# GpSimd's gathers and scatters in engine loops, and the node stage's rows through half tiles

**Profiler page.** How to read it: one execution, slowest core, us unless ns; L and a number is a source line. 1 busy time by engine, 2 the same in 40 slices (tenths; PEclk the granted TensorE clock), 3 DMA queues, 4 the chain that set the end, 5 groups by cost and what they waited for, 6 DMA issues and landing times. The chain is left out here.

```text
span 3816.9 us, 54440 instructions
## 1 busy us (share of the span) xinstructions
PE 2588.9 (68%) x13712; PEld 1790.3 (47%) x13712; DVE 2520.4 (66%) x4680; ACT 1667.7 (44%) x3862; POOL 2203.4 (58%) x2149
## 2 busy tenths in 40 slices
PE   2766882245554467687789858699979998999000
PEld 2666651122222355566545446566656665666000
DVE  5888541388888644366668866577756665788653
ACT  2444332134333200156567711266646665777221
POOL 3777777677777477300067700366654543776676
PEclk9777655577777666688789968899989999999555
DMA  4888402132222233356573224566645554443211
GB/s 102 225 215 221 136 6 63 40 72 69 67 67 67 59 77 79 68 130 138 114 162 93 64 55 104 125 167 173 173 140 151 141 148 117 108 117 96 55 47 30
DMA packets 901959, 408.75 MB, mean 107 GB/s; under 512 B 644319, under 2 KB 824021, under 8 KB 901856
## 3 DMA queue, kind: packets, MB, share of 16 engines
q1 hardware_dynamic: 837868, 379.90, 38.7%
q0 software_dynamic: 64000, 27.78, 3.8%
HBM read 256.36 MB, written 182.59 MB: 115 GB/s over the span
## 5 line engine op out<-in xcount | busy, mean ns | idle before, releaser
L1212 POOL DMA_INDIRECT g_W<-d,pos x400 | 445.7, 1114 | 565.6 <-DMA g_W<-s 456.9
L895 POOL DMA_INDIRECT at_W<-in_x,at_idx x400 | 446.2, 1115 | 118.9 <-issue 111.2
L3210 POOL DMA_INDIRECT rows<-d,pos x200 | 212.4, 1062 | 409.8 <-DMA rows<-s 347.6
L484 POOL DMA_INDIRECT where<-mg_stage_v,mg_stage_i x200 | 238.4, 1192 | 72.0 <-issue 55.9
L960 PE MATMUL at_pA<-ident,at_W 128*128 128x128 f32 x200 | 44.7, 363 | 337.6 <-DMA at_W<-in_x,at_idx 336.9
L1212 POOL DMA_INDIRECT ou_W<-d,pos x200 | 212.2, 1061 | 99.2 <-issue 55.7
L1212 POOL DMA_INDIRECT me_W<-d,pos x200 | 206.3, 1031 | 99.3 <-issue 60.7
L2909 POOL DMA_INDIRECT out<-ou_F,put x200 | 203.6, 1018 | 84.0 <-issue 60.7
L499 POOL DMA_INDIRECT mg_stage_v<-where,mg_stage_i x200 | 206.8, 1034 | 71.8 <-issue 54.9
L960 PEld LDWEIGHTS at_pA<-ident,at_W 128*128 128x128 f32 x200 | 28.7, 180 | 346.2 <-DMA at_W<-in_x,at_idx 288.8
L601 PE MATMUL mg_pXT<-ident,mg_z 128*128 128x128 f32 x388 | 83.3, 354 | 115.2 <-DVE mg_z L762 112.4
(11 more groups left out here) (549 smaller groups left out, 8433.6 us busy)
## 6 DMA issues: line engine op xcount, KB each, us to landing
mg_x<-in_x SPq DMA_DIRECT2D x97, 256.0 KB
x<-mg_z SPq DMA_DIRECT2D x97, 256.0 KB, 5.5
x1T<-mg_zt SPq DMA_DIRECT2D x97, 256.0 KB
at_V<-mlp SPq DMA_DIRECT2D x100, 128.0 KB
s<-g_HS SPq DMA_DIRECT2D x50, 256.0 KB, 2.5
d<-g_HD SPq DMA_DIRECT2D x50, 256.0 KB, 3.5
g_W<-s SPq DMA_DIRECT2D x50, 256.0 KB
g_D<-d SPq DMA_DIRECT2D x50, 256.0 KB
```

Of the source, the lines that this page charges most:

```text
L484: gp.indirect_dma_start(out=k.where, out_offset=bass.IndirectOffsetOnAxis(ap=stage_i[b][:, t:t + 1], axis=0), in_=stage_v[b][:, t:t + 1], ...
L895: gp.indirect_dma_start(out=W[w][b][:, (2 * t + h) * C:(2 * t + h + 1) * C], out_offset=None, in_=a["x"], in_offset=bass.IndirectOffsetOnA ...
L1212: nc.gpsimd.indirect_dma_start(out=slot(w, b, t), out_offset=None, in_=table, in_offset=bass.IndirectOffsetOnAxis(ap=k.pos[:, c:c + 1], ax ...
L3210: nc.gpsimd.indirect_dma_start(out=k.rows[:, c * C:c * C + C], out_offset=None, in_=k.d2, in_offset=bass.IndirectOffsetOnAxis(ap=k.pos[:, ...
```

**Timings so far.**

| | before |
|---|---|
| time, median of 3 runs | 3837.8 us (3821.8 to 3839.57) |
| profiled execution, its own time | 3818.7 us |
| profiled execution, span | 3816.9 us |
| PE busy | 2588.9 us (68%) |
| DVE busy | 2520.4 us (66%) |
| ACT busy | 1667.7 us (44%) |
| POOL busy | 2203.4 us (58%) |
| granted TensorE clock, mean | 0.785 |
| GpSimd's transfers, mean stage | from 1306.9 to 1572.9 us of the span |
| GpSimd's transfers, node stage | from 1921.5 to 2195.0 us |
| GpSimd's gathers, output stage | from 3233.8 to 3517.8 us |
| GpSimd's scatters, output stage | from 3542.1 to 3805.4 us |

**Computes.**

```python
edge_index = jnp.stack([src, dst])
x = _layernorm(x + _L0_gnn_ref(...))                  # edge attention over src, dst
x = _layernorm(x + _L1_gnn_ref(x, W_l, W_r, b, gamma, beta, edge_index))   # mean of neighbours, batch norm, L2 norm
x = _layernorm(x + _L2_gnn_ref(x, src, dst, W, b))    # one-head attention
x = _layernorm(x + _L3_gnn_ref(x, edge_index, W1, b1, W2, b2, W3, b3))     # three graph convolutions, softmax

# the mean layer
summed = segment_sum(x[src], dst); deg = segment_sum(ones, dst)
h = (summed / maximum(deg, 1)) @ W_l + x @ W_r + b
h = relu(batch_norm(h)); out = h / norm(h)
# a convolution
h = x @ W.T
out = segment_sum(h[src] * norm[:, None], dst) + b    # with self loops
```

**Change tried.** In the mean stage, the convolutions and the output, GpSimd's unrolled gathers (and the output's scatters) become engine loops. An index column can't be addressed by a loop variable there, so each step's 8 columns are first copied into a small tile by GpSimd. In the node stage the rows no longer land in `k.rows` at once: they land in two half tiles `V`, GpSimd gathers into these, and copies them on to `k.rows`; SyncE issues the landings between the lanes' loads and stores, and VectorE's dot products are spread over the loop as three per two pairs instead of four.

```diff
-def gather_rows(nc, pool, k, table, slot, landed, got, bound, q):
-
-    w = q % 2
-    for b in range(2):
-        pool.wait_ge(landed[w][b], ring_count(q, w, 16))
-        for t in range(CT):
-            c = (2 * q + b) * CT + t
-            nc.gpsimd.indirect_dma_start(out=slot(w, b, t), out_offset=None, in_=table,
-                                         in_offset=bass.IndirectOffsetOnAxis(ap=k.pos[:, c:c + 1], axis=0),
-                                         bounds_check=bound, oob_is_err=False).then_inc(got[w][b], 16)
+def stage_columns(nc, cols, w, columns, staged, q):
+
+    nc.gpsimd.tensor_copy(cols[w][:, :], columns[:, bass.ds(2 * CT * q, 2 * CT)]).then_inc(staged, 1)
+
+
+def gather_rows(nc, pool, cols, passed, table, slot, landed, got, bound, q, w, b):
+
+    pool.wait_ge(landed[w][b], ring_count(q, w, 16))
+    pool.sem_inc(passed, 1)
+    for t in range(CT):
+        c = b * CT + t
+        nc.gpsimd.indirect_dma_start(out=slot(w, b, t), out_offset=None, in_=table,
+                                     in_offset=bass.IndirectOffsetOnAxis(ap=cols[w][:, c:c + 1], axis=0),
+                                     bounds_check=bound, oob_is_err=False).then_inc(got[w][b], 16)
+
+
+def gather_loop(nc, pool, k, cols, staged, passed, table, slot, landed, got, bound):
+
+    def step(q, w, more=True):
+        pool.wait_ge(staged, q + 1)
+        gather_rows(nc, pool, cols, passed, table, slot, landed, got, bound, q, w, 0)
+        if more:
+            if not isinstance(q, int) or q >= 1:
+                for b in range(2):
+                    pool.wait_ge(got[1 - w][b], ring_count(q - 1, 1 - w, 16 * CT))
+            stage_columns(nc, cols, 1 - w, k.pos, staged, q + 1)
+        gather_rows(nc, pool, cols, passed, table, slot, landed, got, bound, q, w, 1)
+
+    stage_columns(nc, cols, 0, k.pos, staged, 0)
+    step(0, 0)
+    with pool.Fori(0, ITERS // 2 - 1) as j:
+        step(2 * j + 1, 1)
+        step(2 * j + 2, 0)
+    step(ITERS - 2, 1)
+    step(ITERS - 1, 0, more=False)
...
 def output_stage(nc, k, out):
...
-                for q in range(ITERS):
-                    gather(q)
+                gather_loop(nc, pool, k, cols, staged, passed, k.d5, lambda w, b, t: ends(W[w][b])[:, t, 0, :],
+                            landed, got, in_tables)
+                stage_columns(nc, ways, 0, k.put, sent, 0)
                 beside.stored(pool)
-                for q in range(ITERS):
-                    scatter(q)
+                scatter(0, 0)
+                with pool.Fori(0, ITERS // 2 - 1) as j:
+                    scatter(2 * j + 1, 1)
+                    scatter(2 * j + 2, 0)
+                scatter(ITERS - 2, 1)
+                scatter(ITERS - 1, 0)
...
 def dense_stage(nc, k, out):
...
-        W = [g.sb(f"W{w}", [P, G * C]) for w in range(2)]
-        landed = [g.sem(f"landed{n}") for n in range(ITERS // PIECE)]
+        W = g.sb("W", [P, G * C])
+        V = [g.sb(f"V{h}", [P, CT * C]) for h in range(2)]
+        cols = [g.sb(f"cols{w}", [P, G], I32) for w in range(2)]
...
+                def keep(q, h):
+                    pool.wait_ge(got[h], 16 * CT * q + 16 * CT)
+                    nc.gpsimd.tensor_copy(k.rows[:, bass.ds(q * (G * C) + h * CT * C, CT * C)], V[h][:, :])\
+                        .then_inc(kept[h], 1)
+
+                def gather(q, w, h):
+                    pool.wait_ge(landed[h], 16 * q + 16)
+                    pool.sem_inc(passed, 1)
+                    for t in range(CT):
                         nc.gpsimd.indirect_dma_start(
-                            out=k.rows[:, c * C:c * C + C], out_offset=None, in_=k.d2,
-                            in_offset=bass.IndirectOffsetOnAxis(ap=k.pos[:, c:c + 1], axis=0),
-                            bounds_check=bound, oob_is_err=False).then_inc(got[q % 2], 16)
+                            out=V[h][:, t * C:t * C + C], out_offset=None, in_=k.d2,
+                            in_offset=bass.IndirectOffsetOnAxis(ap=cols[w][:, h * CT + t:h * CT + t + 1], axis=0),
+                            bounds_check=bound, oob_is_err=False).then_inc(got[h], 16)
+                        if t == 1:
+                            if h == 1:
+                                keep(q, 0)
+                            elif not isinstance(q, int) or q >= 1:
+                                keep(q - 1, 1)
...
             @block.sync
             def _(sp):
-                def land(n):
-                    for q in range(PIECE * n, PIECE * n + PIECE):
-                        sp.dma_start(groups(k.rows[:, q * G * C:(q + 1) * G * C], G), one(by_pair(k.s2), q))\
-                            .then_inc(landed[n], 16)
+                def land(q):
+                    for h in range(2):
+                        if not isinstance(q, int) or q >= 1:
+                            sp.wait_ge(kept[h], q)
+                        sp.dma_start(groups(V[h][:, :], CT), one(by_chunk(k.s2), 2 * q + h)).then_inc(landed[h], 16)
...
-                for i in range(4):
-                    load(i, i % 2)
-                    land(i)
-                land(4)
+                land(0)
+                load(0, 0)
+                load(1, 1)
+                land(1)
+                land(2)
+                load(2, 0)
+                load(3, 1)
                 with sp.Fori(0, pairs // 2 - 2) as j:
-                    load(2 * j + 4, 0)
-                    store(2 * j)
-                    load(2 * j + 5, 1)
-                    store(2 * j + 1)
+                    for w in range(2):
+                        land(4 * j + (2 * w + 3))
+                        land(4 * j + (2 * w + 4))
+                        load(2 * j + (w + 4), w)
+                        store(2 * j + w)
+                land(ITERS - 2)
+                land(ITERS - 1)
                 load(pairs - 1, 0)
...
                 with dve.Fori(0, trips) as j:
                     step(2 * j + 3, 2 * j + 2, 2 * j + 1, 1)
-                    dots(4 * j + 1, 1)
-                    dots(4 * j + 2, 0)
+                    dots(3 * j + 1)
                     step(2 * j + 4, 2 * j + 3, 2 * j + 2, 0)
-                    dots(4 * j + 3, 1)
-                    dots(4 * j + 4, 0)
+                    dots(3 * j + 2)
+                    dots(3 * j + 3)
...
-                for q in range(4 * trips + 1, ITERS):
-                    dots(q, q % 2)
+                for q in range(3 * trips + 1, ITERS):
+                    dots(q)
```

More of the change, by code:

```diff
@@ L1600, in mean_stage @@
                                        for n in ("landed", "got", "d1_in", "agg_out"))
+        cols = pairs("cols", [P, 2 * CT], I32); staged = g.sem("staged"); passed = g.sem("passed")
         e = {n: g.sem(n) for n in ("starts", "turned", "summed", "back", "mean", "masked", "gram")}
@@ L1606, in _ @@
                 bound = pool.to_reg(EP - 1)
-                for q in range(ITERS):
-                    gather_rows(nc, pool, k, k.d1, lambda w, b, t: W[w][b][:, t * C:t * C + C], landed, got, bound, q)
+                gather_loop(nc, pool, k, cols, staged, passed, k.d1, lambda w, b, t: W[w][b][:, t * C:t * C + C],
+                            landed, got, bound)
             @block.sync
@@ L2385, in _ @@
                 bound = pool.to_reg(EP - 1)
-                for q in range(ITERS):
-                    gather_rows(nc, pool, k, k.d3, lambda w, b, t: ends(W[w][b])[:, t, 0, :], landed, got, bound, q)
+                gather_loop(nc, pool, k, cols, staged, passed, k.d3, lambda w, b, t: ends(W[w][b])[:, t, 0, :],
+                            landed, got, bound)
             @block.sync
@@ L2628, in _ @@
                 bound = pool.to_reg(EP - 1)
-                for q in range(ITERS):
-                    gather_rows(nc, pool, k, k.d4, lambda w, b, t: W[w][b][:, t * H:t * H + H], landed, got, bound, q)
+                gather_loop(nc, pool, k, cols, staged, passed, k.d4, lambda w, b, t: W[w][b][:, t * H:t * H + H],
+                            landed, got, bound)
             @block.sync
@@ L2885, in output_stage @@
         G3 = g.sb("G3", [P, NT * C])
+        cols = pairs("cols", [P, 2 * CT], I32); ways = pairs("ways", [P, 2 * CT], I32)
+        staged = g.sem("staged"); sent = g.sem("sent"); passed = g.sem("passed")
         pA = [g.ps(f"pA{b}", [P, CE]) for b in range(2)]
@@ L2898, in _, with scatter @@
                 in_tables, in_out = pool.to_reg(EP - 1), pool.to_reg(N - 1)
[L2900 to L2904, removed]
+                def scatter(q, w):
+                    pool.wait_ge(sent, q + 1)
                     for b in range(2):
                         pool.wait_ge(e["norm"], last_of(q, b))
+                        pool.sem_inc(passed, 1)
                         for t in range(CT):
-                            c = (2 * q + b) * CT + t
+                            c = b * CT + t
                             nc.gpsimd.indirect_dma_start(
-                                out=out, out_offset=bass.IndirectOffsetOnAxis(ap=k.put[:, c:c + 1], axis=0),
```

(99 more changed lines are left out.)

**Forecast.** GpSimd's pace was taken to set the mean stage, the final scatters and, after the change, the node stage. Terms +70 (node) +9 (mean) +9 (scatters) +2 = 90 us, less some slack, gave 3915 us, range 3860 to 3965.

**Outcome.** Change in run time: +2.2%.

| | before | after |
|---|---|---|
| time, median of 10 runs | 3832.78 us (3803.75 to 3850.39) | 3913.85 us (3897.49 to 3932.7) |
| ratio of the times | | 1.0216, 95% interval 1.018 to 1.0251 |
| span of the profiled execution | 3816.9 us | 3914.7 us |
| POOL busy | 2203.4 us (58%) | 2293.3 us (59%) |
| mean granted TensorE clock | 0.785 | 0.776 |

What follows compares the result with a forecast made beforehand.

Steps and rivals of the forecast that it cites:

- the loops outside the node stage: Mean stage, scatters and output: loop overhead there entered the sum as +9, +9 and +2 us.
- slack that it couldn't name: Whole kernel: an unsized deduction from the 90 us sum, for slack the prediction did not see.
- the strongest way that it saw to a faster kernel: Reload hides wholly, node stage 10 us shorter, loops cost nothing: about 3815 us; chance of faster 0.04.
- A GpSimd step of 12 to 14 us, 13 in the middle: Node stage: a step of 8 gathers, 10.9 us before, takes 12 to 14 us through half-tile reloads.
- The last lane load at about 2228 us, the stage's end near 2290: Node stage: last lane load behind 24 steps, about 2228 instead of 2149; end near 2290 instead of 2221.
- The node stage about 70 us longer: Node stage: ends near 2290 instead of 2221, about 70 us longer, carrying the sum.
- 8 to 10 us in the mean stage for loops: Mean stage: column copy and semaphores add 0.3 to 0.4 us per step of 8, times 25.
- As much in the scatters: Final scatters: the loop adds as much as in the mean stage, 8 to 10 us.
- 0 to 5 us in the output's gathers: Output's gathers: little idle GpSimd time there, so the loop costs 0 to 5 us.
- No gain from the loop form per transfer: GpSimd transfers: looped `at` gathers take 1.12 us with the same 0.30 us issue, so looping saves nothing each.

**Why the prediction was right.**

It gave 3915 us with a range of 3860 to 3965, and 3913.85 us was measured. The main cause of the loss is the one it named. In the node stage the lanes' loads and stores stand in SyncE's queue behind the landings of the attention's rows, which wait for GpSimd; SyncE waited 244.1 us there for GpSimd's copies. So two GpSimd steps (a step is eight gathers with their copies) of 13.0 us each (326.1 us from the first gather to the last, for 25 steps) became the period of a lane pair, 26.3 us instead of 18.3, and the stage took 386.5 instead of 311.1 us. With three row steps per two pairs in SyncE's loop instead of four, and GpSimd's work unchanged, the period fell to 20.2 us and the stage to 335.1 us in the traced execution, and the kernel to 3877.49 us in the median. With GpSimd copying each half tile twice the stage grew to 409.3 us. With the node stage as before and all other loops kept, the kernel took 3833.07 us, ratio 1.0004 (0.9978 to 1.003) to the kernel before.

That the forecast came within 2 us is partly luck, for its errors cancel. It counted from 3837.8 us, the median of three runs, where ten gave 3832.78. It put the loops outside the node stage at 20 us, where the kernel with these loops alone lies at most 0.3%, some 11 us, over the kernel before; it put the node stage at 70 us, where the trace has 75.4; and it took some 13 us off for slack that it couldn't name. Two of its figures don't follow from its terms: 24 steps of 13 us after 1913 us end at 2225 and not 2228 us, and the strongest way that it saw to a faster kernel, 10 us less in the node stage and nothing for the loops, gives about 3828 and not 3815 us.

Point by point:

- *A GpSimd step of 12 to 14 us, 13 in the middle:* 13.0 us. The size was right, the reason for the most part not. The prediction had it from a reload of the half tile that ends a little after the other half's gathers. Waiting for landings is only 12.0 us in the whole stage, 2.9 of them for the first landing, which is no reload; a half tile landed in 2.2 us in the median, where 3 were estimated. Of the 57.5 us that GpSimd's row work, busy and idle, grew by, the copies are 25.0 us, waits for the gathers to land before a copy 11.3, column copies 5.3, and the gathers with the idle time before them 15.9, the 12.0 among it.
- *The last lane load at about 2228 us, the stage's end near 2290:* 2234.7 and 2300.0. The last load came 321.2 us after the first, where 312 were forecast. Landing, pipeline and nine trailing dot products (four before) were put at 64 us after that load and took 65.3. What the five more dot products cost by themselves no run shows; before, the same stretch took 71.4 us.
- *The node stage about 70 us longer:* 75.4.
- *8 to 10 us in the mean stage for loops:* 4.8. The 25 column copies are 7.4 us, but the gather behind a copy starts 0.16 us after it, where it would have stood 0.30 us behind a gather. Between these gathers' end and the node stage 3.9 us came back, so what the kernel lost by them is not shown.
- *As much in the scatters:* this term of the sum was mis-sized; it is 0.5 us. The column copies are there (9.2 us), but the idle time before the transfers fell by 3.4 us (without the first one), and the transfers themselves by 4.7 us. Their median stayed (978 and 977 ns), but of the 200 some 34 took about 1.2 us before and some 12 after. Why fewer were long the traces don't say.
- *0 to 5 us in the output's gathers:* 2.0 (284.0 to 286.0 us).
- *No gain from the loop form per transfer:* right in the mean stage (1.03 and 1.04 us); in the scatters there was the small one just told.
- *Less some for slack that I don't see:* this was a guess. The terms as the traces have them, 75.4 + 4.8 + 2.0 + 0.5, are 82.7 us, close to the difference of the medians, 81.1 us, without it.

Another account, that GpSimd's copies slow the lanes by getting in VectorE's way, explains little. VectorE was busy 250.4 us in the node stage against 245.9; products with two inputs in SBUF took up to 0.94 us now and then (before: up to 0.76), with a median of 0.69. And with the copies unchanged the lanes had most of their pace back, a pair every 20.2 us, once SyncE's order let them.

**What to carry to other kernels.**

A wait that an issuing queue makes for one stream is a wait for every stream behind it: before a free-running helper is tied to a queue that also feeds the main pipeline, compare the helper's time per turn with the pipeline's period. Here two helper steps of 13.0 us stood against 18.3 us. Changing only the number of steps per turn, from four to three per two lane pairs, took back 51.4 of the stage's 75.4 us and 36 of the kernel's 81. Turning unrolled transfers on GpSimd into a loop was nearly free here, with the copy of the indices staged ahead: 3833.07 us with these loops alone, at most 0.3% over the kernel before.

**What the runs showed of the hardware that was not expected.**

**The granted clock of one stage differs widely between traces, though its code is the same.** The attention stage has the same code in all of these kernels. Windows of it, from its first memset to the first of the next stage (us, then PE, PEld, DVE, ACT and POOL busy with counts, granted clock as a share of 2.4 GHz, DMA share, GB/s): the kernel before,

```profile
2222.88:2436.62 213.74, 156.60 (x874) 118.76 (x874) 142.63 (x194) 29.28 (x78) 0.00 (x0) 0.82 0.44 92
```

the kernel after,

```profile
2302.18:2533.57 231.39, 179.06 (x874) 134.39 (x874) 143.85 (x194) 29.29 (x78) 0.00 (x0) 0.73 0.41 85
```

three row steps per two pairs,

```profile
2251.70:2451.00 199.30, 135.89 (x874) 103.41 (x874) 142.15 (x194) 29.27 (x78) 0.00 (x0) 0.92 0.47 99
```

and the node stage as before.

```profile
2227.40:2463.60 236.20, 188.78 (x874) 142.54 (x874) 143.83 (x194) 29.28 (x78) 0.00 (x0) 0.69 0.40 83
```

With the half tiles copied twice it took 238.2 us at 0.69. So 199 to 238 us for the same work, in step with the clock: 39 us, half of what the change cost. In the two longest, stretches of 50 us have a mean granted clock of 0.70 to 0.74, between the two levels of 1.2 and 2.4 GHz (0.5 and 1.0), all the way; in the two shortest the later stretches hold 0.98 to 1.0, and there TensorE is busy about 75% of the time instead of 86 to 90%. That the length doesn't follow the node stage's form is shown by the kernel with the node stage as before having one of the longest. Each trace is of another kernel, but executions of one kernel differ too: the ten of the changed kernel ran from 3895.7 us at a mean clock of 0.785 to 3930.9 us at 0.772, in which stage is not on record. What decides it stays open. The 17.7 us that the two traces differ by there are therefore not put down to the change.

**A copy on GpSimd took between 0.39 and 0.87 us for the same 128x256 elements.** In the trace after (ns min/median/max):

```profile
L3246 POOL COPY rows<-de_V x50: 393/404/872, 1923.4 to 2244.3; 128x256 f32 x44, 128x256 f32<-128x256 f32 x6
```

Of the 50 copies, 15 took 0.52 us or more, and each of these began while a VectorE product or sum with both inputs in SBUF was running. The other 35 took 0.39 to 0.42 us. Of these, 31 began while no product or sum was running, three beside one that reads PSUM (`de_pY`), and one 0.17 us before the end of one with both inputs in SBUF. The Trainium skill, "SBUF — State Buffer", section "Who interferes with whom", says that a VectorE instruction with two inputs in SBUF contends with a GpSimd instruction that reads SBUF. The trace agrees with it; no run here took VectorE's work away from beside the copies.
